# A language-model tower kernel: the low part of Q, the identity of the experts and one transpose of split maxima in other units

## The diff under test

The low part of Q for the next sequence comes after unit 14 of GpSimd instead of after unit 12. In the first sequence, adding the identity to the expert weights comes after units 29 and 31 instead of 34 and 37. The transpose of the third group's split maxima (g = 2) comes in TensorE's unit 17 instead of 16; in unit 17 the code puts it behind `pv(s, 1, 0)`, and ScalarE's copy of it moves by one unit too. Beside these, five pieces of the layernorm of a later sequence on VectorE move from units 21, 22 and 23 to 23, 25 and 29.

```diff
@@ GpSimd, body
-                        if t == 12:
+                        if t == 14:
                             low_part(f, 0)
                         if t == 16:
                             rest(f, 1)
                         if t == 19:
                             low_part(f, 1)
-                    if first and t in (34, 37):
-                        add_identity(t // 37)
+                    if first and t in (29, 31):
+                        add_identity(t // 31)
@@ ScalarE, body
-                    if t in (6, 16, 27):
+                    if t in (6, 17, 27):
                         max_row(s, g + 1, misc((3, 8, 13)[g]))
@@ VectorE, body
-                        for piece in {16: (0,), 17: (1,), 18: (2, 3), 21: (4, 5), 22: (6, 7), 23: (8,),
+                        for piece in {16: (0,), 17: (1,), 18: (2, 3), 23: (4, 5), 25: (6, 7), 29: (8,),
                                       33: (9,), 34: (10,)}.get(t, ()):
                             if n.c < B:
                                 front_norm(n, piece)
@@ TensorE, body
-                    if t == 16:
+                    if t == 17:
                         if first:
                             pe.wait_ge(turned.sem, turned.at(f, 8))
                         elif last:
                             pe.wait_ge(h2_rdy.sem, h2_rdy.at(b, 1))
                         else:
                             pe.wait_ge(aT_rdy.sem, aT_rdy.at(b, 1))
                         turn_max(s, 2, misc(8))
```

## The computation

```python
h = embedding(x)                                  # 8 x 512 tokens, 8000 x 256 table
h = h + attention(layernorm(h))                   # 16 heads of 16, RoPE, causal softmax, W_qkv, W_o
n = layernorm(h)
e = argmax(n @ gate_w.T)                          # one of 8 experts for each token
h = h + n + n @ expert_w[e].T
```

## Baseline

| | before |
|---|---|
| time, median of 3 runs | 622.37 us |
| profiled execution, its own time | 616.68 us |
| its span in the trace | 615.0 us |
| TensorE matmul busy (PE) | 528.6 us, 86% |
| VectorE busy (DVE) | 439.2 us, 71% |
| ScalarE busy (ACT) | 290.2 us, 47% |
| GpSimd busy (POOL) | 328.2 us, 53% |
| chain that ended last, by engine | PE 71%, DVE 15%, DMA 4%, issue 4% |
| granted TensorE clock, mean | 0.944 of full speed |

### Its profile

The page is one execution under the profiler, slowest core; times in us unless marked ns, Lnnn a source line. Parts: engine busy times, 40 slices in busy tenths (PEclk is TensorE's granted clock), DMA queues, the critical chain, the costliest instruction groups (busy, mean ns, idle before and its releaser), DMA issues.

```text
span 615.0 us, 11969 instructions
## 1 busy us (share of the span) xinstructions
PE 528.6 (86%) x3680; PEld 297.3 (48%) x3680; DVE 439.2 (71%) x1172; ACT 290.2 (47%) x553; POOL 328.2 (53%) x534
## 2 busy tenths in 40 slices
PE   0637989798999899899989998999899989997692
PEld 0323435345554564456445644664565543575461
DVE  3486787679977997789779977896788776255131
ACT  0030475356646554646475547464746544522120
POOL 4500487357647655854586468326833424355573
PEclk9987989899999999989999999999999986899697
DMA  5034233013321332133123312221222661665880
GB/s 132 18 99 151 110 82 98 26 26 86 86 92 37 92 87 76 48 84 87 71 54 83 85 70 70 64 80 69 73 77 76 126 88 62 188 174 183 241 271 9
DMA packets 47900, 57.33 MB, mean 93 GB/s; under 512 B 8785, under 2 KB 38640, under 8 KB 47704
## 3 DMA queue, kind: packets, MB, share of 16 engines
q1 hardware_dynamic: 40238, 41.08, 25.3%
q0 software_dynamic: 6016, 14.05, 6.2%
q10 hardware_dynamic: 1584, 1.44, 0.8%
HBM read 18.76 MB, written 16.07 MB: 57 GB/s over the span
## 4 chain that ended last, share of the span: by engine, by line
PE 71%; DVE 15%; DMA 4%; issue 4%; ACT 1%; SPq 1%; POOL 1%; ACTq 1%; POOLq 0%; DVEq 0%
PE ps L1106 13%; PE ps L1087 11%; PE ps L1069 10%; PE ps L1026 9%; PE ps L1034 9%; DVE negm L726 4%; PE ps L1017 4%; PE ps L1332 3%; PE ps L1072 3%; PE ps L1049 2%; PE ps L1116 2%; DVE mparts L736 2%; DVE qk L719 1%; SPq L286 1%; PE ps L1321 1%
## 5 line engine op out<-in xcount | busy, mean ns | idle before, releaser
L726 DVE TENSOR_REDUCE negm<-ps 128x1 f32<-128x384 f32 (+3 forms) x352 | 218.6, 635 | 71.6 <-PE ps L1072 66.6
L558 ACT ACTIVATE probs<-ps 128x512 f32<-128x512 f32 (+1 forms) x352 | 191.8, 558 | 158.8 <-PE ps L1087 133.6
L430 POOL TENSOR_SCALAR_AFFINE_SELECT probs<-probs 128x128 f32<-128x128 f32 (+2 forms) x352 | 120.0, 348 | 218.6 <-ACT probs L558 216.0
L1069 PE MATMUL ps<-ks,qs 96*128 96x384 bf16 (+3 forms) x512 | 135.3, 310 | 3.0 <-DVE negm L726 2.9
L1087 PE MATMUL ps<-qs,ks 99*128 99x256 bf16 (+3 forms) x512 | 132.6, 312 | 1.9 <-ACT probs L558 1.7
L1106 PE MATMUL ps<-probs,vbuf 128*32 128x512 f32 (+3 forms) x1024 | 100.5, 466 | 0.6 <-POOL probs L430 0.5
L1072 PE MATMUL ps<-causal,idb 128*128 128x128 bf16 x384 | 83.3, 225 | 0.0
L1087 PEld LDWEIGHTS ps<-qs,ks 99*128 99x128 bf16 x512 | 47.8, 101 | 71.5 <-issue 33.2
L1026 PE MATMUL ps<-xnT,wqk 128*128 128x512 f32 x128 | 69.6, 636 | 3.0 <-DVE qk L719 2.3
L1069 PEld LDWEIGHTS ps<-ks,qs 96*128 96x128 bf16 x512 | 48.0, 99 | 43.5 <-DVE negm L726 18.1
L514 ACT ACTIVATE xnT<-ps 128x256 f32<-128x256 f32 (+1 forms) x56 | 24.9, 445 | 81.1 <-PE ps L1321 50.2
(11 more groups left out here) (100 smaller groups left out, 658.2 us busy)
## 6 DMA issues: line engine op xcount, KB each, us to landing
qs<-parts SPq DMA_DIRECT2D x186, 64.0 KB
ks<-parts SPq DMA_DIRECT2D x176, 64.0 KB
qs<-routed_rows SPq DMA_DIRECT2D x20, 258.0 KB, 3.4
ks<-routed_rows SPq DMA_DIRECT2D x20, 258.0 KB, 3.3
routed_rows<-pad SPq DMA_DIRECT2D x9, 258.0 KB, 6.7
we<-in_w_exp SPq DMA_DIRECT2D x1, 2048.0 KB, 9.1
ks<-parts ACTq DMA_DIRECT2D x16, 64.0 KB
wqk<-in_w_qk SPq DMA_DIRECT2D x1, 512.0 KB, 3.6
```

Source lines behind the costliest of these rows:

```text
L430: nc.gpsimd.affine_select(out=v, in_=v, compare_op=ALU.is_ge, fill=zero, base=0, pattern=[[0, U2[k][2]], [1, P]], channel_multiplier=-1).t ...
L558: nc.scalar.activation(probs[:, n % RING, 0:w], ps[:, S2B + n % 2, 0:w], ACT.Exp, scale=HEAD_DIM ** -0.5).then_inc(exped.sem, 1)
L726: nc.vector.tensor_reduce(negm[:, g % 2, h0:h0 + n, i], ps[:, S1B + at % 3, 0:n * (i + 1) * P].rearrange("p (h w) -> p h w", h=n), AX.X, A ...
L1069: mm = pe.matmul(ps[:, bank, x_ * w:(x_ + 1) * w], q[0:TROWS, hd, i * P:(i + 1) * P], kk[0:TROWS, hd, 0:w], start=i > 0, stop=i == 0 and x ...
```

## Timing with the edit

Slower: a run takes 1.9% more time than it did.

The changed kernel took 632.36 us (median of 4 runs, 629.22 to 634.4); the kernel before took 623.18 us beside it (4 runs, 620.74 to 625.95). The ratio is 1.0187, 95% interval 1.0138 to 1.0236: about 1.9% slower.

What follows compares the result with a forecast made beforehand. TensorE was taken as the limit where the change acts, stopping once in each sequence. A gain of about 1.2 us in each of seven sequences, 8.4 us in all, gave 614.0 us, range 607.5 to 619.5.

Steps and rivals of the forecast that it cites:

- 0.3 us of wait: TensorE, reaching the transpose near 321.7 us, would wait 0.3 us for the split of the third group, ending near 322.0.
- The first cast stays blocked: VectorE's split, third group: the low part, moved to about 319.13 us, still starts just ahead of the cast at 319.20.
- the split ends about 0.5 us later: VectorE's split of the third group's maxima would end about 0.5 us later, near 322.0 us.
- PV and one score unit of each pass fill the stop: TensorE, ahead of the transpose: about 1.7 us of work would fill the 1.66 us wait for the split maxima.
- PV must have the mask early, so the low part must move: GpSimd: unit 14's mask, batched at 320.68 us behind the low part, would be ready before PV if that moved.
- The gain per sequence, about 1.2 us: TensorE's stop: 1.66 - 0.3 us, less some waits for delayed maxima, in each of seven sequences preparing a next one.
- The layernorm pieces and the identity lie off the chain: Moving the layernorm pieces and the identity would not touch the chain; nothing was counted for them.
- The way to the other side: Low part delays split and later maxima, score units wait: 0.9 us in seven sequences, about 628.7 us; slower by over 1%: 0.05.

## Review

### Why the prediction was wrong

The change was forecast to bring the time from 622.37 us to 614.0 us; the changed kernel took 632.36 us against 623.18 us of the kernel before beside it, 1.9% slower.

**The main cause.** With the low part of Q after unit 14, GpSimd starts its next large subtraction, K's remainder (K less its high part, line 416), only two masks behind it instead of four. That is 0.09 us ahead of the last subtraction of VectorE's split, which then takes 2.06 us instead of 0.21 us. TensorE, for which 0.3 us of wait was forecast there, stops 1.87 us at the transpose of the split, and in five of six middle sequences its granted clock fell to the lower level at that stop or just behind it. With K's remainder moved one unit later, and nothing of the change taken back, the kernel ran at 0.9866 of the time before; with the low part alone put back, at 0.9888; with the low part alone moved, at 1.0368; the whole change at 1.0187.

**The first cast stays blocked: right.** It was forecast that the low part would start just ahead of the cast and hold it until it ended. It started 0.10 us ahead and held it for 2.07 us instead of 1.57 us.

**The step that failed: the split ends about 0.5 us later.** The forecast took the three operations behind the cast at their old durations and saw one GpSimd operation where two stand in the queue. Moving the first by two units took away two of the four masks between it and the second, and the second ran into the end of the split. So the split ended not 0.5 us later against its start but about 2.4 us (4.67 us from the start of the cast to the end of line 742, 325.30 to 329.97, against 2.30 us before, 319.20 to 321.50).

**PV and one score unit of each pass fill the stop: right in the work, about 1.7 us, but with a new wait ahead and another stop behind.** The stop was 4.02 us with the low part moved alone and 1.87 us with the transpose moved as well. Of the 2.15 us between them 1.67 us is work, and 0.48 us is a wait for an exponential that the score unit now has ahead of the transpose; the forecast did not have it. The 0.3 us of wait that the forecast left became 1.87 us and this 0.48 us.

**PV must have the mask early, so the low part must move: not needed.** With the low part behind unit 12 and the transpose in unit 17, PV waited 0.22 us for its mask, and that kernel was 1.1% faster than before.

**The gain per sequence, about 1.2 us: too large even without the second hold.** With K's remainder one unit later the wait at this place did fall by 1.2 us, from 1.66 us at the transpose to 0.48 us at the score unit. But the three middle sequences that compare, at full clock, took 58.5 us against 59.0 us before, 0.5 us less: a new wait of 0.27 us for the rows of the other layernorm and about 0.4 us more of matmul busy time took the rest. That kernel's ratio, 0.9866 (0.9813 to 0.992), meets the forecast's own, 614.0 / 622.37 = 0.9865, by luck. Part of it is clock, which the forecast did not count: the low clock was granted in one middle sequence instead of two. In the profiled executions the spans differ by 4.8 us (615.0 and 610.2 us), not by the 8.4 us of the forecast. And the first sequence, which the forecast counted with the others, gained nothing: 58.2 us before, 58.2 us with the whole change, 59.0 us with K's remainder one unit later.

**The layernorm pieces and the identity lie off the chain: nearly.** The wait for the other layernorm's rows was 4.9 us in six places with the moves and 3.0 us in two without them; the times do not tell the two kernels apart.

**The way to the other side.** The rival named a delayed split whose maxima the score units wait for, with 628.7 us. The side was right and the split was at fault, but TensorE stood at the transpose, not in the score units (their matmuls waited 2.2 us in all for maxima, 2.9 us before), and the reason was a second hold, not 0.5 us of delay in the first.

### What to carry to other kernels

When an operation of GpSimd is moved, look at every GpSimd operation behind it as well: the work between them changes, so they start at another time against the other engines. Each large subtraction of GpSimd here that started ahead of an operation of VectorE's split, and still ran then, held it to the subtraction's own end, for up to 2.07 us. A held operation shows as a long duration and as busy time, not as idle time; compare the shortest and the longest of one line. Where the order of two such starts is decided by 0.1 us, it was decided the same way in every middle sequence here, so leave more room than that.

### What the runs showed of the hardware that was not expected

In the split of the third group, in the middle sequences, the holds are all or nothing: a 128x16 cast or subtraction took 0.17 to 0.24 us, or it ended 0.03 us behind GpSimd's subtraction (1.56 to 1.57 us or 2.05 to 2.07 us, by how long that still ran). GpSimd's masks hold too, but a mask is short. In the kernel before:

```profile
169.81 0.29 POOL L430 TENSOR_SCALAR_AFFINE_SELECT probs<-probs 128x128 f32<-128x128 f32 x1 [0.58 <-ACT probs L558]
169.85 0.28 DVE L738 TENSOR_TENSOR mrest<-negm,mparts 128x16 f32<-128x16 f32 x1
```

The subtraction of line 738 ended 0.03 us behind the mask. Beside masks lines 738, 740 and 742 took 0.17 to 0.30 us, with one exception: in the last sequence the cast of line 740 took 1.12 us beside a row of masks, in all kernels but the one with the identity and the layernorm pieces put back. What held it is not shown.

The granted clock often fell at a stop or just behind it, and not in proportion to its length. With stops of 1.66 us it fell to 0.50 in two of six middle sequences, with stops of 1.87 us (and the wait of 0.48 us ahead of them) in eleven of twelve (the changed kernel and the one with the other moves undone), and with stops of 4.02 us in all six. A sequence with such a fall was 1.6 us longer in the kernel before (60.6 us against 59.0 us). It also fell without any stop at that transpose, once in the middle sequences with K's remainder one unit later and twice with the low part put back, so a stop there is not the only thing that goes ahead of it.
